# All 128 rows instead of 64 in the first score matmul of each attention head

## The diff under test

The first score matmul reads all 128 rows of both planes. Rows 64 to 127 of plane 1 of `qk`, which nothing wrote before, are set to zero once, in the set-up, for all three buffers, so q's low part is multiplied by zeros there. TensorE waits once, ahead of its first attention work, for that write.

```diff
-        wq_scaled = sem("wq_scaled")
+        wq_scaled, k_padded = sem("wq_scaled"), sem("k_padded")
...
             pe.wait_ge(setup_dve, SETUP_DVE)
             pe.wait_ge(wq_scaled, 1)
+            pe.wait_ge(k_padded, 1)
...
                 h = qk[:, hd % 3]
                 for tt in range(TT):
                     cut = slice(tt * P, tt * P + P)
-                    mm(ps_s[:, tt * TOK:(tt + 1) * TOK], h[0:DH, 0, cut], h[0:DH, 1, :], start=True, stop=False)
+                    mm(ps_s[:, tt * TOK:(tt + 1) * TOK], h[:, 0, cut], h[:, 1, :], start=True, stop=False)
                     last = mm(ps_s[:, tt * TOK:(tt + 1) * TOK], h[:, 0, cut], h[:, 2, :], start=False, stop=True)
                 last.then_inc(scored, 1)
...
             tt_(gat_row[:], gat_row[:], srow["b_self"], ALU.add).then_inc(setup_dve, 1)
+            V.memset(qk[DH:, :, 1, :].bitcast(F32), 0.0).then_inc(k_padded, 1)
             V.memset(wait_pad[:, 0:1], 0.0).then_inc(dve_mid, 1)
```

## The program it belongs to

```python
# B, T, DIM = 32, 256, 256;  HEADS, DH = 16, 64
qkv = x @ W_qkv
q, k, v = jnp.split(qkv, 3, axis=-1)          # each (B, T, HEADS * DH), then (B, T, HEADS, DH)
...
attn = jnp.einsum('bqhd,bkhd->bhqk', q, k) * scale
attn = jax.nn.softmax(attn, axis=-1)
out = jnp.einsum('bhqk,bkhd->bqhd', attn, v).reshape(Bq, Tq, INNER)
return out @ W_out + b_out
```

## The kernel as it stood

| what | value |
|---|---|
| time, median of three runs | 5119.75 us |
| profiled execution, its span | 5124.5 us |
| TensorE matmul, busy | 4529.3 us, 88% |
| TensorE weight load, busy | 3732.1 us, 73% |
| VectorE, busy | 3352.9 us, 65% |
| ScalarE, busy | 2540.5 us, 50% |
| GpSimd, busy | 558.9 us, 11% |
| mean granted TensorE clock | 0.921 of full speed |
| chain of waits that ended last | PE 50%, DVE 22%, ACT 14%, issue 12% |

### Its profile

How to read it: one execution, slowest core, us unless ns; L and a number is a source line. 1 busy time by engine, 2 the same in 40 slices (tenths; PEclk the granted TensorE clock), 3 DMA queues, 4 the chain that set the end, 5 groups by cost and what they waited for, 6 DMA issues and landing times.

```text
span 5124.5 us, 70779 instructions
## 1 busy us (share of the span) xinstructions
PE 4529.3 (88%) x22492; PEld 3732.1 (73%) x22492; DVE 3352.9 (65%) x7820; ACT 2540.5 (50%) x6407; POOL 558.9 (11%) x806
## 2 busy tenths in 40 slices
PE   6888898998899898899898889898889898889886
PEld 4677777777777777777777777777777777777774
DVE  3566766666766666766666776666776666776642
ACT  2554555555555555555555555555555455555431
POOL 0001110111110111110111110111110111110110
PEclk8899999999999999999999999999999999999987
DMA  4000000000000000000000000000000000000000
GB/s 150 4 10 13 9 10 5 12 12 12 9 10 5 12 12 12 9 10 5 12 12 12 9 10 5 12 12 12 9 10 5 12 12 12 9 10 5 10 9 5
DMA packets 33338, 67.57 MB, mean 13 GB/s; under 512 B 4192, under 2 KB 12384, under 8 KB 32384
## 3 DMA queue, kind: packets, MB, share of 16 engines
q1 hardware_dynamic: 33152, 65.81, 4.1%
HBM read 57.31 MB, written 8.49 MB: 13 GB/s over the span
## 4 chain that ended last, share of the span: by engine, by line
PE 50%; DVE 22%; ACT 14%; issue 12%; POOL 1%; DVEq 0%; DMA 0%; ACTq 0%; POOLq 0%; SPq 0%
PE ps_m L392 5%; PE ps_b L400 5%; PE ps_p L392 4%; PE ps_b L409 4%; ACT probs L778 4%; PE ps_b L392 4%; PE ps_m L409 3%; PE ps_s L443 3%; PE ps_s L444 3%; DVE neg_max L1065 3%; PE ps_p L431 3%; PE ps_t L384 3%; PE ps_m L400 2%; PE ps_m L557 2%; ACT qk L768 2%
## 5 line engine op out<-in xcount | busy, mean ns | idle before, releaser
L778 ACT ACTIVATE probs<-ps_s,neg_max 128x256 f32<-128x256 f32 x1024 | 476.2, 471 | 1054.3 <-DVE neg_max L1065 1051.8
L1065 DVE TENSOR_REDUCE neg_max<-ps_s 128x2 f32<-128x512 f32 x512 | 349.5, 683 | 418.8 <-PE ps_s L444 412.8
L431 PE MATMUL ps_p<-ha,w_wqkv 128*128 128x256 f32 x2048 | 497.9, 387 | 2.8 <-DVE v L1092 1.7
L784 ACT ACTIVATE probs_t<-ps_t 128x512 fp32r<-128x512 f32 x512 | 304.6, 595 | 361.4 <-PE ps_t L384 359.6
L384 PE MATMUL ps_b<-masks,tmp_back 128*128 128x128 f32 x768 | 138.8, 310 | 322.8 <-DVE tmp_back L1042 277.0
L443 PE MATMUL ps_s<-qk 64*128 64x256 f32 x1024 | 412.1, 402 | 10.5 <-DVE qk L1088 10.5
L384 PE MATMUL ps_t<-masks,probs 128*128 128x128 f32 x2048 | 345.3, 295 | 83.6 <-DVE probs L1073 81.6
L431 PEld LDWEIGHTS ps_p<-ha,w_wqkv 128*128 128x128 f32 x2048 | 381.0, 194 | 48.2 <-DVE v L1092 1.9
L444 PE MATMUL ps_s<-qk 128*128 128x256 f32 x1024 | 411.3, 402 | 0.0
L1087 DVE TENSOR_TENSOR qk<-ps_p,qk 64x256 fp32r<-64x256 f32 x512 | 216.5, 423 | 297.6 <-ACT qk L769 276.3
L768 ACT ACTIVATE qk<-ps_p 64x512 fp32r<-64x512 f32 x512 | 302.2, 590 | 170.8 <-PE ps_p L431 167.7
(11 more groups left out here) (205 smaller groups left out, 9038.0 us busy)
## 6 DMA issues: line engine op xcount, KB each, us to landing
adj<-in_adj SPq DMA_DIRECT2D x32, 440.0 KB, 4.3
xa<-in_x SPq DMA_DIRECT2D x32, 256.0 KB, 2.6
mod_rows<-mod_rows_scratch SPq DMA_DIRECT2D x32, 256.0 KB, 3.7
out<-tmp_back SPq DMA_DIRECT2D x32, 256.0 KB, 2.1
w_w<-in_w SPq DMA_DIRECT2D x4, 1024.0 KB, 10.9
g_msa<-mod_rows_scratch SPq DMA_DIRECT2D x32, 128.0 KB, 2.9
cond_row<-in_cond SPq DMA_DIRECT2D x32, 128.0 KB, 3.4
tmp<-in_w_mod SPq DMA_DIRECT2D x13, 256.0 KB, 2.7
```

The source lines that it names most:

```text
L431: last = mm(bank_p[:, c, :], w["wqkv"][:, kk, c * INNER + k * P:c * INNER + k * P + P], ha[:, kk, :], start=(kk == 0), stop=(kk == 1))
L778: last = go(probs[:, hd % 2, tt, :], ps_s[:, tt * TOK:(tt + 1) * TOK], ACT.Exp, bias=neg_max[:, hd % 2, tt:tt + 1], accum_out=row_sum[:, h ...
L1065: V.tensor_reduce(neg_max[:, hd % 2, :], ps_s[:].rearrange("p (a b) -> p a b", a=2), AX.X, ALU.max, negate=True).then_inc(max_ready, 1)
```

## Measured

Run time went down by 2.5%.

The changed kernel took 4993.74 us, median of four runs (4993.4 to 4994.72), beside 5120.65 us for the kernel before, median of its four. The ratio is 0.9751 with a 95% interval of 0.9737 to 0.9765: 127 us less.

What follows compares the result with a forecast made beforehand. TensorE, busy 88% of the span and half of the chain of waits, was taken to bound most of the kernel. About 1050 on-path matmuls x 0.17 us gave 179 us, trimmed to 175: 4945 us, between 4870 and 5010 us.

Steps and rivals of the forecast that it cites:

- the mechanism: Score matmuls: with 128 rows everywhere, weight loads slip under the running matmuls instead of running in series at 64/128-row steps.
- What one matmul saves: Each score matmul on TensorE: 0.31 - 0.141 = 0.17 us saved, 348 us of TensorE time for 2048 matmuls.
- How much of it lies on the path: Score matmuls on the chain of waits: 328 us, about 1050 of 2048, giving 179 us; the others' gain becomes waiting.
- a little of the 179 is lost where a second path takes over: On the chain of waits: a small unsized loss from the 179 us; with a small win, 175 us is left.
- the wait of 0.17 us ahead of a head's first score matmul: Weight load before a head's first score matmul waited 0.17 us; a little of that was to be won.
- a lower granted clock through more active rows: TensorE's half of the span 10% longer: 256 us lost outweigh 179 us gained, 5197 us; chance of slower 0.02.
- The second way: Score matmuls' weight loads stay in series for another reason, leaving 5120 us; likelier than the lower clock; chance within 0.2% 0.05.

## Review

### Why the prediction was right or wrong

The forecast was 4945 us, 175 us less than before, in a range of 4870 to 5010 us. The time was 4994 us, 127 us less. The main cause is that the score matmuls lost their steps between 64 and 128 rows (0.31 us each, now 0.12 us), in seven heads whose score matmuls were on the chain of waits: the change in these seven alone gave 121 us. The direction and the mechanism were right, and the gain was put too high by 48 us.

**The main cause of the gain.** A matmul over 64 rows next to one over 128 rows keeps the weight load from running under the matmul in front. In the kernel before, the four score matmuls of a head alternated 64, 128, 64, 128 and started 0.31 us apart; with 128 rows throughout they start 0.12 us apart. With the 64-row matmuls kept but ordered 128, 64, 64, 128, so that two steps are left instead of four, the kernel took 5038.9 us instead of 5126.4, and the one load between two 64-row neighbours ran ahead of its matmul, while those at the two steps did not. With 96 rows, which alternate with 128 as well, the time was that of the full change (0.9746 and 0.9751 of before). The Trainium skill, "TensorEngine Tiling (Array Packing)", section "Tiling Modes", has a rule that fits this: changing the tiling mode drains TensorE, and its modes divide the rows into 128, 64 or 32. The runs agree, with 0.31 us at a step between 64 and 128 rows and 0.12 us without one. That a plain 64-row matmul enters the 64-row mode is an inference from this, and which mode 96 rows fall into is not said there; the runs show only that they cost nothing beside 128.

**What one matmul saves.** The forecast took 0.31 - 0.141 = 0.17 us, with the matmuls of the weighting of v as its model, and 348 us of TensorE time for 2048 matmuls. Measured were 0.19 us between starts, and 361 us less busy time. This term held and was, if anything, a little low.

**How much of it lies on the path.** The forecast read from the chain of waits that score matmuls held 6.4% of the span, 328 us, and divided by 0.31 us: about 1050 of 2048 matmuls, and so 179 us. The chain of the whole trace has 912 of them, since those at the lower clock level took about 0.5 us each. The two small errors cancel, 912 x 0.19 = 173 us, and over the whole trace the seven heads on the chain became 178 us shorter on TensorE (from 315 to 136 us by the modelled ends). That the place of a head decides was right as well: with 128 rows in only these seven heads the kernel was 121 us faster, with 128 rows in only the other nine 9 us faster, although the nine heads became 225 us shorter on TensorE.

**The term that was mis-sized** is the last one, that only "a little of the 179 is lost where a second path takes over". About 50 us were lost, and the wait of 0.17 us ahead of a head's first score matmul, from which the forecast hoped to win a little back, did not make up for it. The chain's share is a limit on the gain: shortening a path brings its whole length only as long as no other path becomes the longest. The chain of before, at the scores of head 0 (start us, us, what):

```profile
2430.20 0.44 PE ps_t L384 x4
2430.64 0.32 PE ps_s L443
2430.96 0.31 PE ps_s L444
2431.27 0.31 PE ps_s L443
2431.58 0.32 PE ps_s L444
...
2434.06 0.95 PE ps_o L464 x8
```

The chain of the kernel after, at the weighting that ends the same slot:

```profile
2361.64 0.49 ACT probs_t L764
2362.14 0.02 issue
2362.16 0.70 DVE probs_t L1059
2362.86 0.04 issue
2362.91 0.73 PE ps_o L444 x4
```

Before, transposes, scores, projection and weighting ran back to back on TensorE, and the score matmuls covered the time in which ScalarE and VectorE copied the transposed probabilities. Now TensorE is through with them sooner and stands in the middle of the weighting until VectorE has written `probs_t`. TensorE's timeline of the slot, before and after (parts left out are marked):

```profile
2430.04 0.60 PE L384 MATMUL ps_t<-masks,probs 128*128 128x128 f32 x4
...
2433.71 1.30 PE L464 MATMUL ps_o<-probs_t,v 128*128 128x256 f32 x8
```

```profile
2358.79 0.60 PE L364 MATMUL ps_t<-masks,probs 128*128 128x128 f32 x4
...
2361.88 0.83 PE L444 MATMUL ps_o<-probs_t,v 128*128 128x256 f32 x4
2362.91 0.73 PE L444 MATMUL ps_o<-probs_t,v 128*128 128x256 f32 x4 [0.20 <-DVE probs_t L1059]
2363.63 0.66 PE L364 MATMUL ps_b<-masks,tmp_back 128*128 128x128 f32 x4
```

The weighting starts 3.67 us behind the transposes before and 3.09 us after, but the work behind it starts 4.85 us behind them before (at 2434.89 us) and 4.84 us after: in this slot the 0.58 us are given back whole.

The wait of the weighting for `probs_t` grew from 2.5 to 58.4 us in the whole run, which is of the size of the 50 us, though no run here sizes the loss by cause. Of the seven heads only three, 1, 4 and 15, still have their score matmuls on the chain after the change in most sequences (31, 25 and 30 of 32); heads 0, 5, 7 and 14 have left it (at most 3 of 32). When VectorE's normalising was cut to 16 of 256 columns in both kernels, the same change was worth 157 us instead of 127. This doesn't confirm the loss: the score matmuls held more of the chain there (7.7% instead of 6.4% of the span), and the granted clock rose more (0.923 to 0.941).

**The largest wait was never TensorE's to win.** Once in a sequence, ahead of head 14, TensorE stands still for VectorE, which works through its list in order. Two pieces of VectorE's list after, just ahead of that point:

```profile
2484.57 0.76 DVE L1298 SCALAR_TENSOR_TENSOR x_back<-ps_b,cond_row 128x256 f32<-128x256 f32 x2
...
2488.84 1.60 DVE L1023 TENSOR_SCALAR tmp_back<-x_back,rstd_back 128x256 f32<-128x256 f32 x2 [0.45 <-POOL rstd_back L1468]
```

VectorE is busy for 10.50 of the 11.40 us from 2479.0 to 2490.4, and TensorE's longest wait grew from 8.5 to 9.7 us, 277 to 311 us in all. What heads just ahead of it save is given back there: with 128 rows in the nine heads off the chain alone this wait is 311.3 us, with the seven alone 276.9 us.

**The ways to the other side.** The forecast named a lower granted clock through more active rows, which would have cost 256 us. It did not come: the mean clock was 0.921 before and 0.928 after. It rather gave a little: with two levels, 1.2 and 2.4 GHz, these means stand for about 810 us at the lower level before and 719 us after. By an estimate from TensorE's busy time at that level without the score matmuls (454 and 414 us), which takes about half as long at the upper one, this is worth about 20 of the 127 us if all of it lay on the chain; no run holds the clock fixed. The second way, loads that stay in series for another reason, fell with the 0.12 us between starts.

### What to carry to other kernels

Look for matmuls over 64 rows between matmuls over 128 rows: where a weight load starts together with its own matmul and not under the one ahead, pad the operand with zeros once, or order the matmuls so that equal ones are neighbours. Take the saving per instruction times the instructions on the chain of waits as an upper limit (a change of the clock aside) and not as the forecast; then ask, at each place, what the saved work had been hiding. Work off the chain can be left out of the sum, and so of the edit: nine of sixteen heads were worth 9 us together.

### What the runs showed of the hardware

- At a step between 64 and 128 rows, in either direction, the weight load runs in series with the matmul ahead: 0.31 us between starts instead of 0.12 us for 256 columns. At the lower clock level it is 0.51 instead of 0.21 us. Two neighbouring 64-row matmuls overlap as 128-row ones do: a load at 2399.49 us for a matmul at 2399.60 us, with 0.12 us between the modelled ends.
- Steps between 96 and 128 rows cost nothing: 0.12 us between starts, and the same time of the kernel (4994.3 us, beside 4993.7 us with 128 rows). Multiplying 64 rows of zeros instead of 32 cost no time that can be seen, and the mean granted clock was no lower than with the 64-row matmuls (0.928 and 0.921).
- The Trainium skill, "TensorE: Matmul & The Clock Gate", section "The mechanism" on packing small matmuls, says that weight loads overlap with running matmuls only where the row groups differ. The rows after contradict this for one full group: loads and matmuls over the same 128 rows overlap, with loads of 0.19 us and starts 0.12 us apart. The same section also names loads into a background weight buffer as ones that are pulled ahead; that would fit, but no trace here shows which buffer a load goes to.
